# Two-layer graph kernel: score bias moved from TensorE columns to VectorE sums over a transposed Wq, first transposes evicted by halves, earlier gate for the bulk loads

### What is the reference?

```python
h = relu(layernorm(x))
query = h @ Wq.T + bq
keyt  = h @ Wk.T + bk
value = h @ Wv.T + bv
w = adj * exp(query @ keyt.T)
x = x + (w / sum(w, axis=2)) @ value          # layer 0
h = relu(layernorm(x))
q, k = split(h @ Wqk); v = h @ Wv1
s = mask * sum(q * (adj @ (k * mask)), -1) / sqrt(256)
x = x + softmax(s, axis=1)[:, :, None] * v    # layer 1
```

### What was edited?

1. The score bias leaves TensorE: the four one-column products are gone. A new 256 KB load brings Wq transposed, a 1 KB load (ScalarE's queue) brings bk as one row, one TensorE product of ones with that row, behind the warm-up products, spreads it over all partitions in PSUM, and VectorE makes the bias with two multiply-and-sum instructions of 128x256. Warm-up products go from 13 to 11.
2. The first graph's transposes go to PSUM so that the first two tiles fill one bank (5) and the other two lie in banks 0 and 1. ScalarE and VectorE evict the first half before M0 is evicted, the second half after.
3. The bulk loads wait for the first weight part instead of the fourth row statistic. The order is now Wv, Wq transposed, x of the second graph, Wqk, adjT and the rest.
4. The low part of Wv is made by GpSimd instead of VectorE.
5. In the first projection the products with M0's high part stand ahead of those with its low part.

```diff
-    WARM_UPS = 13
+    WARM_UPS = 11
...
+        bk_all = ps[:, 0, D:2 * D]
+        BANK_TR_FIRST = (5, 0, 1)
...
+        def first_half(h):
+            return h[:, :, 2 * P:4 * P]
+
+        def second_half(h):
+            return h[:, :, 0:2 * P]
+
+        first_half_psum = ps[:, BANK_TR_FIRST[0], :].rearrange("p (k c) -> p k c", k=KD)
+        second_half_psum = ps[:, BANK_TR_FIRST[1]:BANK_TR_FIRST[2] + 1, 0:2 * P]
...
-            sp.wait_ge(stats1, T)
+            sp.wait_ge(w_landed[0], DMA)
             sp.dma_start(wvT_sb[:], wvT.rearrange("(p k) d -> p k d", p=P)).then_inc(wv_landed, DMA)
+            sp.dma_start(wqT_sb[:], wqT.rearrange("(p k) d -> p k d", p=P)).then_inc(wqT_landed, DMA)
             sp.dma_start(x_in[1][:], x_rows[1]).then_inc(x_landed[1][0], DMA)
             sp.dma_start(wqkT_sb[:], wqkT.rearrange("(p k) d -> p k d", p=P)).then_inc(wqk_landed, DMA)
...
+            pool.wait_ge(wvh_ready, 1)
+            nc.gpsimd.tensor_tensor(Wvl[:, :, 0:D], wvT_sb[:], f32(Wvh[:, :, 0:D]), ALU.subtract).then_inc(wv_ready, 1)
             power(ve1, rstd1, var1, 1, rstd1_ready)
...
+            nc.scalar.dma_start(bk_row[:], bk.rearrange("(a d) -> a d", a=1)).then_inc(bk_landed, DMA)
...
+            act.wait_ge(half_psum, 1)
+            nc.scalar.activation(first_half(hT[0][0]), first_half_psum, ACT.Relu).then_inc(half_high, 1)
             act.wait_ge(m0_psum, 1)
             nc.scalar.activation(M0h[:, 0], ps[:, BANK_M0, 0:D], ACT.Identity).then_inc(m0h_ready[0], 1)
-            hT_high(first, 0)
-            hT_high(first, 1)
+            for k in range(KD):
+                act.wait_ge(hT_psum, k + 1)
+                nc.scalar.activation(second_half(hT[0][0])[:, k], ps[:, BANK_TR_FIRST[1 + k], 0:2 * P], ACT.Relu
+                                     ).then_inc(hTh_ready, 1)
...
-            act.wait_ge(bias_ready, 1)
+            act.wait_ge(sbias_ready, KD)
             sT_high(first, 0)
...
+            hh, hl = hT[0]
+            dve.wait_ge(half_high, 1)
+            nc.vector.scalar_tensor_tensor(out=first_half(hl), in0=first_half_psum, scalar=0.0, in1=f32(first_half(hh)),
+                                           op0=ALU.max, op1=ALU.subtract).then_inc(hTl_ready, 1)
             M0_low(0)
...
-            hT_low(first, 0)
-            hT_low(first, 1)
+            dve.wait_ge(hTh_ready, KD)
+            nc.vector.scalar_tensor_tensor(out=second_half(hl), in0=second_half_psum, scalar=0.0, in1=f32(second_half(hh)),
+                                           op0=ALU.max, op1=ALU.subtract).then_inc(hTl_ready, 1)
...
             dve.wait_ge(bias_psum, 1)
-            nc.vector.tensor_copy(bias_cols[:], ps[:, BANK_BIAS:BANK_BIAS + KD, 0:4]).then_inc(bias_ready, 1)
-            dve.wait_ge(wvh_ready, 1)
-            nc.vector.tensor_tensor(Wvl[:, :, 0:D], wvT_sb[:], f32(Wvh[:, :, 0:D]), ALU.subtract).then_inc(wv_ready, 1)
+            nc.vector.tensor_copy(bqbk_cols[:], ps[:, BANK_BIAS, 2:4]).then_inc(bias_ready, 1)
+            dve.wait_ge(wqT_landed, DMA)
+            dve.wait_ge(bk_psum, 1)
+            for k in range(KD):
+                nc.vector.tensor_tensor_reduce(out=wq_products[:, k], in0=wqT_sb[:, k], in1=bk_all, scale=1.0, scalar=0.0,
+                                               op0=ALU.mult, op1=ALU.add, accum_out=sbias[:, k:k + 1]
+                                               ).then_inc(sbias_ready, 1)
             dve.wait_ge(x_landed[1][0], DMA)
             stats(second, 0)
...
+            pe.wait_ge(bk_landed, DMA)
+            nc.tensor.matmul(bk_all, ones[0:1], bk_row[:], start=True, stop=True).then_inc(bk_psum, 1)
...
             for k in range(KD):
                 M0_block(k, 0)
-            for k in range(KD):
-                score_bias(k, 0)
...
             transpose_first_h(1)
-            for k in range(KD):
-                score_bias(k, 1)
...
                     pe.wait_ge(hTh_ready, q + 1)
+                    pe.wait_ge(m0h_ready[q], 1)
+                    for k in range(KD):
+                        accumulate(ps[:, bank + k], [(M0h[:, q, k * P:(k + 1) * P], hh[:, q])], begins=q == 0, ends=False)
                     pe.wait_ge(m0_ready, q + 1)
                     for k in range(KD):
-                        cols = slice(k * P, (k + 1) * P)
-                        accumulate(ps[:, bank + k], [(M0h[:, q, cols], hh[:, q]), (M0l[:, q, cols], hh[:, q])],
-                                   begins=q == 0, ends=False)
+                        accumulate(ps[:, bank + k], [(M0l[:, q, k * P:(k + 1) * P], hh[:, q])], begins=False, ends=False)
```

More of the change, by code:

```diff
@@ L27, in count, with graph_layers_kernel @@
         return self.number * per + k
-def graph_layers_kernel(nc, x, adj, adjT, nodemask, w_first, wvT, bv, wqkT, wv1, out):
+def graph_layers_kernel(nc, x, adj, adjT, nodemask, w_first, wvT, wqT, bk, bv, wqkT, wv1, out):
     B, N, D = x.shape
@@ L111, in graph_layers_kernel @@
         wvT_sb, wqkT_sb, wv1_sb = sb("wvT_sb", [P, KD, D]), sb("wqkT_sb", [P, 2 * KD, D]), sb("wv1_sb", [P, KD, D])
-        bv_all = sb("bv_all", [P, D])
+        bv_all, bk_row = sb("bv_all", [P, D]), sb("bk_row", [1, D])
+        wqT_sb, wq_products = sb("wqT_sb", [P, KD, D]), sb("wq_products", [P, KD, D])
         w_products = sb("w_products", [P, T, N])
@@ L125, in graph_layers_kernel @@
         bqbk_parts = sb("bqbk_parts", [P, 2], F32R)
-        bias_cols = sb("bias_cols", [P, KD, 4])
-        sbias, bqbk_high, bqbk_low = bias_cols[:, :, 0], bias_cols[:, 0, 2:3], bias_cols[:, 0, 3:4]
+        sbias, bqbk_cols = sb("sbias", [P, KD]), sb("bqbk_cols", [P, 2])
+        bqbk_high, bqbk_low = bqbk_cols[:, 0:1], bqbk_cols[:, 1:2]
         soft = [sb(f"soft{i}", [P, T]) for i in range(B)]
@@ L148, in graph_layers_kernel @@
         wv_landed, wv1_landed, bv_landed = sem("wv_landed"), sem("wv1_landed"), sem("bv_landed")
+        wqT_landed, bk_landed, bk_psum = sem("wqT_landed"), sem("bk_landed"), sem("bk_psum")
         ones_ready, const_ready, v_ones = sem("ones_ready"), sem("const_ready"), sem("v_ones")
@@ L153, in graph_layers_kernel @@
         wvh_ready, wvcol_ready, wv_ready = sem("wvh_ready"), sem("wvcol_ready"), sem("wv_ready")
-        bias_psum, bias_ready = sem("bias_psum"), sem("bias_ready")
+        bias_psum, bias_ready, sbias_ready = sem("bias_psum"), sem("bias_ready"), sem("sbias_ready")
         wqkh_ready, wqkl_ready = sem("wqkh_ready"), sem("wqkl_ready")
@@ L164, in graph_layers_kernel @@
         xn_by_dve, xn_by_act, xbv_ready = sem("xn_by_dve"), sem("xn_by_act"), sem("xbv_ready")
+        half_psum, half_high = sem("half_psum"), sem("half_high")
         hT_psum, hTh_ready, hTl_ready = sem("hT_psum"), sem("hTh_ready"), sem("hTl_ready")
@@ L606, in _ @@
             nc.vector.tensor_copy(bqbk_parts[:, 0:1], bqbk_col[:]).then_inc(bqbk_ready, 1)
+            dve.wait_ge(bqbk_ready, 3)
+            nc.vector.tensor_tensor(bqbk_parts[:, 1:2], bqbk_col[:], f32(bqbk_parts[:, 0:1]), ALU.subtract
+                                    ).then_inc(bqbk_ready, 1)
             def M0_low(k):
@@ L611, in M0_low @@
                                         ).then_inc(m0_ready, 1)
+            hh, hl = hT[0]
+            dve.wait_ge(half_high, 1)
+            nc.vector.scalar_tensor_tensor(out=first_half(hl), in0=first_half_psum, scalar=0.0, in1=f32(first_half(hh)),
+                                           op0=ALU.max, op1=ALU.subtract).then_inc(hTl_ready, 1)
             M0_low(0)
-            dve.wait_ge(bqbk_ready, 3)
-            nc.vector.tensor_tensor(bqbk_parts[:, 1:2], bqbk_col[:], f32(bqbk_parts[:, 0:1]), ALU.subtract
-                                    ).then_inc(bqbk_ready, 1)
             dve.wait_ge(m0_psum, KD)
@@ L731, in transpose_first_h @@
                 for k in range(KD):
-                    for t in TILES1[2 * half:2 * half + 2]:
-                        mm = nc.tensor.transpose(ps[:, BANK_TR + k, t * P:(t + 1) * P], xn[:, t, k * P:(k + 1) * P],
-                                                 ident[:])
+                    for i in range(2):
+                        bank, col = (BANK_TR_FIRST[1 + k], i * P) if half else (BANK_TR_FIRST[0], (2 * k + i) * P)
+                        mm = nc.tensor.transpose(ps[:, bank, col:col + P],
+                                                 xn[:, TILES1[2 * half + i], k * P:(k + 1) * P], ident[:])
                     if half == 1:
                         mm.then_inc(hT_psum, 1)
+                if half == 0:
+                    mm.then_inc(half_psum, 1)
             def transpose_second_h():
@@ L885, in _ @@
             warm_up(WARM_UPS)
-            def score_bias(k, q):
-                return nc.tensor.matmul(ps[:, BANK_BIAS + k, 0:1], wq_bq[:, q, k * P:(k + 1) * P], bk_col[:, q:q + 1],
-                                        start=q == 0, stop=q == KD - 1)
+            pe.wait_ge(bk_landed, DMA)
+            nc.tensor.matmul(bk_all, ones[0:1], bk_row[:], start=True, stop=True).then_inc(bk_psum, 1)
```

(3 more changed lines are left out.)

### What does the profiler show before the change?

The page is one execution under the profiler, slowest core; times in us unless marked ns, Lnnn a source line. Parts: engine busy times, 40 slices in busy tenths (PEclk is TensorE's granted clock), DMA queues, the critical chain, the costliest instruction groups (busy, mean ns, idle before and its releaser), DMA issues.

```text
span 74.8 us, 1224 instructions; the slowest of 8 cores (73.9 to 74.8 us)
## 1 busy us (share of the span) xinstructions
PE 69.6 (93%) x427; PEld 62.2 (83%) x427; DVE 56.9 (76%) x173; ACT 32.5 (43%) x62; POOL 25.7 (34%) x28
## 2 busy tenths in 40 slices
PE   4994999989999999999999999999999999999940
PEld 4983988978888899999888889998888888899930
DVE  1029689699999919999969998598898878974450
ACT  3304763657988636003769983000055150415400
POOL 4003400057329930002499999200700000217300
PEclk9999999999999999999999999999999999999999
DMA  0693089899779899950000000000000000000563
GB/s 0 195 250 119 1 275 282 223 175 307 104 93 241 296 399 426 385 227 22 0 0 0 4 0 0 0 0 0 0 0 9 0 0 0 0 4 0 210 241 110
DMA packets 3174, 8.60 MB, mean 115 GB/s; under 512 B 352, under 2 KB 992, under 8 KB 2784
## 3 DMA queue, kind: packets, MB, share of 16 engines
q1 hardware_dynamic: 3024, 8.27, 37.0%
q10 hardware_dynamic: 144, 0.26, 1.0%
HBM read 7.48 MB, written 1.05 MB: 114 GB/s over the span
## 4 chain that ended last, share of the span: by engine, by line
PE 74%; DMA 14%; DVE 7%; issue 1%; SPq 0%
PE ps L717 70%; DMA x_in<-x 14%; DVE st L423 4%; PE ps L724 4%; DVE sTl L481 1%; DVE x L707 1%; SPq L200 0%; DVE mean_var L444 0%; DVE ve L446 0%; DVE mom L428 0%; PE ps L877 0%; DVE ve L436 0%; PE ps L873 0%; DVE mom L433 0%; PE ps L869 0%
## 5 line engine op out<-in xcount | busy, mean ns | idle before, releaser
L233 POOL TENSOR_TENSOR rstd<-ve,neg_half 128x4 f32<-128x4 f32 x3 | 3.5, 1177 | 21.2 <-DVE ve L436 21.2
L249 POOL TENSOR_TENSOR adj_in<-adj_in,mask_all 128x512 f32<-128x512 f32 x8 | 10.0, 1285 | 1.0 <-DVE xn L465 1.0
L717 PE MATMUL ps<-vh,Ph 128*128 128x258 f32 x32 | 7.8, 281 | 0.0
L717 PE MATMUL ps<-vl,Ph 128*128 128x256 f32 x32 | 7.8, 281 | 0.0
L254 POOL TENSOR_TENSOR x<-sv,x 128x256 f32<-128x256 f32 x4 | 2.9, 735 | 13.5 <-ACT sv L341 13.4
L717 PE MATMUL ps<-hTh,sTh 128*128 128x512 f32 x16 | 6.5, 408 | 0.3 <-DVE sTl L481 0.3
L423 DVE BATCH_NORM_STATS2 st<-x_in 128x6 f32<-128x256 f32 x8 | 2.9, 414 | 4.8 <-DMA x_in<-x 4.8
L717 PE MATMUL ps<-hTl,sTh 128*128 128x512 f32 x16 | 6.3, 391 | 0.0
L717 PEld LDWEIGHTS ps<-vh,Ph 128*128 128x128 f32 x32 | 6.0, 189 | 0.0
L717 PEld LDWEIGHTS ps<-vl,Ph 128*128 128x128 f32 x32 | 6.0, 188 | 0.0
L504 DVE TENSOR_TENSOR ps<-ps,adjT_in 128x512 f32<-128x512 f32 x8 | 5.4, 694 | 0.8 <-ACT ps L315 0.8
(11 more groups left out here) (156 smaller groups left out, 201.7 us busy)
## 6 DMA issues: line engine op xcount, KB each, us to landing
adj_in<-adj SPq DMA_DIRECT2D x2, 1024.0 KB, 18.8
adjT_in<-adjT SPq DMA_DIRECT2D x2, 512.0 KB, 10.5
adjT_in<-adjT SPq DMA_DIRECT2D x1, 1024.0 KB, 19.2
x_in<-x SPq DMA_DIRECT2D x1, 512.0 KB, 6.2
wqkT_sb<-wqkT SPq DMA_DIRECT2D x1, 512.0 KB, 7.0
mask_all<-nodemask SPq DMA_DIRECT2D x2, 256.0 KB, 16.4
out<-x SPq DMA_DIRECT2D x2, 256.0 KB, 2.3
out<-x SPq DMA_DIRECT2D x4, 128.0 KB, 1.9
```

The source lines that it names most:

```text
L233: nc.gpsimd.tensor_tensor(rstd[:], ve[:], neg_half[:], ALU.pow).then_inc(rstd_sem, 1)
L249: nc.gpsimd.tensor_tensor(adj_t, adj_t, mask_all[n.number][:], ALU.mult).then_inc(adjm_ready, 1)
L717: mm = nc.tensor.matmul(out_ap, stationary, moving, start=begins and i == 0, stop=ends and i == len(pairs) - 1)
```

### How fast was the old version?

| | before |
|---|---|
| time, median of 3 runs | 76.58 us (76.43 to 76.77) |
| the profiled execution's own time | 76.63 us |
| span of its slowest core (core 4) | 74.8 us (all cores: 73.9 to 74.8) |
| granted TensorE clock, all cores | 0.994 to 1.000 |
| PE busy | 69.6 us, 93% of the span |
| DVE busy | 56.9 us, 76% |
| ACT busy | 32.5 us, 43% |
| POOL busy | 25.7 us, 34% |
| chain that ended last, by engine | PE 74%, DMA 14%, DVE 7%, issue 1% |
| POOL multiply, 128x512 float32 | 1285 ns each |

### What was predicted before the run?

The prediction took the load of the second graph's x as the bound: +0.9 us for the extra 256 KB, -0.4 for the gate, sum +0.5; written as 76.58 + 0.45 = 77.03 us, predicted 77.0, range 76.5 to 77.5.

### What happened to the run time?

Change in run time: +1.1%.

| | before | after |
|---|---|---|
| median of 10 runs | 76.52 us (76.39 to 77.06) | 77.48 us (76.86 to 77.73) |
| ratio, 95% interval | | 1.0110 (1.0085 to 1.0134) |
| span of the slowest core in the profiled execution | 74.8 us | 75.8 us (all cores: 74.1 to 75.8) |
| that execution's own time | 76.63 us | 77.56 us |
| PE, DVE, POOL busy on that core | 69.6, 56.9, 25.7 us | 71.7, 57.0, 27.0 us |

What follows compares the result with a forecast made beforehand.

Steps and rivals of the forecast that it cites:

- where the loss comes from: Ahead of the first scores: the second graph's x sets the end, and 256 KB ahead of it make it land near 14.2 us.
- the gain of the gate: At the start of the bulk loads: issue at 6.68 us with the first weights instead of 7.08, 0.4 us gained.
- the price of the load: In the load queue ahead of the second graph's x: 256 KB of transposed Wq cost 0.65 to 1.2 us, say 0.9.
- the engines' part: Before the projection: dropped one-column products, split eviction and reordering bring TensorE there perhaps 0.3 us sooner, then it waits longer.
- The two sums: On VectorE, for the score bias: near 0.4 us each, fitting while VectorE waits for the second graph's x.
- GpSimd's low part of Wv: Ahead of the values: about 1.3 us behind ScalarE's copy at 11.38, ready at about 13, when values begin.

### Why was the prediction right in its direction and short in its size?

**The main cause of the slowdown is the 256 KB load of transposed Wq, put ahead of the second graph's x.** The kernel before with that load added and nothing that reads it took 1.0081 (1.0056 to 1.0107) of the time before. With the new gate as well (the bulk loads wait for the first weights and not for VectorE's statistics) it took 1.0115 (1.0082 to 1.0148); the whole change took 1.0110 (1.0085 to 1.0134), and the changed kernel without the load 0.9970 (0.9936 to 1.0003), from six of its ten executions; with all ten its median is 76.54 us against 76.52 before. The path is short: x lands later, VectorE's statistics start later (14.06 us on core 0 instead of 12.81), behind them in its order comes the low part of s, and TensorE waits 0.59 to 1.15 us ahead of the first scores on six of eight cores, where before it waited 0.22 and 0.29 us on two. Behind that point the chain of waits is nearly all TensorE, so the delay reaches the end.

**Right: where the loss comes from.** The prediction said that, where the change acts, the end is set by the landing of the second graph's x and not by TensorE, and that the extra 256 KB delay it. Before the change that held for two of eight cores, the slowest among them; after it, for six. It named 77.0 us, in a range of 76.5 to 77.5; measured were 77.48, 0.02 us inside its upper end. It gave a slowdown by over 0.5% the highest chance, 0.53. The Trainium skill, page "DMA: Bandwidth & Descriptors", section "Queues, rings and completion order", says that each of the 16 DMA engines takes the descriptors of a ring in their order. The trace agrees: on core 0 of the changed kernel Wv, transposed Wq, x and Wqk were issued in this order and landed in it, at 9.6, 11.0, 14.0 and 15.8 us.

**Wrong step: the gain of the gate.** The prediction took 0.4 us off its sum, since the new gate opens with the first weights (6.68 us) and the old one with the statistics (7.08). It read both on core 4 alone, the slowest and one of the latest to issue. On the eight cores the old gate opened at 5.80 to 7.08 us, three times before 6 us, in the mean 0.23 us sooner than in the changed kernel. The gate alone on the kernel before changed nothing: 0.9992 (0.9971 to 1.0013), where 0.4 us would be 0.995. Without this term the sum is 0.9 us, and 0.84 (0.65 to 1.03) were measured. (The prediction's sum was 0.5 us and its time was written with 0.45, for no stated reason.)

**Held in the time, missed in the landing: the price of the load.** It was put at 0.9 us, between 0.65 and 1.2, by the gaps between landings on one core, as a delay of x that passes to the end one for one. Measured in time on the kernel before, it is 0.62 us (0.43 to 0.82) with the old gate and 0.88 us (0.63 to 1.13) with the new one. The two overlap, so whether the gate changes the price is open. But x itself was delayed by more: in the mean of the eight cores it landed at 12.0 us in the kernel before, at 13.3 with the load and the old gate, at 13.8 with the load and the new one, and at 13.7 in the changed kernel (one profiled execution each). Before, x landed on six cores ahead of the moment when VectorE was free for it, by 0.2 to 2.0 us, and the latest core's x was only just late (TensorE waited 0.29 us). The load used that slack up, and now the latest of many decides. Of the 1.3 and 1.8 us by which x landed later, 0.62 and 0.88 us reached the time. So two errors worked against each other: the delay of x was taken too small, and the part of it that reaches the end too large. That the price in time came out near 0.9 is partly luck. The prediction treated one core's landing as the landing.

**Right while x is late: the engines' part is off the path.** The prediction said that the one-column products that went away, the eviction by halves and the reordered projection bring TensorE to the projection perhaps 0.3 us sooner, and that it then waits longer for x. On core 0 it was 0.62 us sooner, counted from M0 (3.13 us instead of 3.75), and the values start 5.98 us after M0 (12.76 less 6.78) instead of 6.62 (13.24 less 6.62). On the seven cores at full pace that second gain is 0.23 to 0.64 us. It does not shorten the six cores that wait for x. With the load left out the six executions that count are at 0.9970, an interval that touches 1. The two sums took 0.41 and 0.42 us, as forecast, and were done at 12.4, well ahead of x at 14.04. GpSimd's low part of Wv took 1.31 us, as forecast, and on core 0 was ready at 12.04, ahead of the values at 12.76. That holds because Wv landed early there, at 9.6. In the changed kernel without the load one core got Wv at 11.44, its TensorE waited 0.32 us for GpSimd's part, and that core was the slowest. So the move to GpSimd is the next candidate for a limit once x is no longer late.

**A side effect that was not forecast, and is not the cause.** In the profiled execution the slowest core was not one that waits for x: TensorE ran its first products behind the warm-up near half pace there (2.08 us for the first M0 products instead of 1.13), and the core ended 0.4 us behind the next. With 13 warm-up products instead of 11 the trace had no such core and the time was the same, 1.0102 (1.0075 to 1.0128, from five of six executions; the sixth had one core 2.3 us behind the next). And the kernel before with the load and the new gate had the whole loss, 1.0115, with 13 warm-up products and the old order of the engines. So the half pace is not needed for the slowdown; how often it raises the slowest core of the changed kernel a little further is open.

### What carries over to other kernels?

A load that is added to a stream is paid by what lands behind it: before moving work from an engine onto a new operand, look which load ends a wait, and whether the new bytes go ahead of it. No run here put the load behind x, so what that order would cost is not measured. Where the metric is the slowest core, read the wait on all cores before pricing it: a gain that shows on one core (0.4 us here) can be nothing over eight, and a delay that most cores could absorb is paid by the one that lands last. An experiment with the load alone, read by nobody, prices it directly.

### What did the runs show of the hardware that was not expected?

- The same load of 512 KB, x of the second graph, took 5.6 to 6.7 us from issue to landing over the eight cores of one execution of the changed kernel, 4.0 to 6.2 us in one of the kernel before, and 7.25 us on one core of the kernel before with the 256 KB load put ahead of it.
- A load takes its place in the issuing queue too: on every core of both profiled executions x was issued 0.37 us behind the first bulk load with that load alone ahead of it, and 0.84 to 0.86 us with two ahead of it.
- TensorE's first products can run near half pace on one core and not on others, in the same program and execution: 22 warm-up records in 5.07 us on both core 0 and core 2, then 1.13 us for the M0 products on core 0 and 2.08 us on core 2, without any idle time in front on core 2, and with the granted clock recorded as 1.00. In that stretch the durations of known products show the pace, and the recorded clock does not.
- With the product that spreads bk moved behind the first M0 products, five of six executions had one or two cores at 77.5 to 77.8 us, 3 us behind most others, at a recorded clock of 1.0 on most of them. The cause has not been shown.
